# Squared distance as a polynomial of one logarithm in a hyperbolic attention stage, and first moments over four sequences

## The edit

In the hyperbolic stage the squared distance is a polynomial of degree five in one logarithm (a product of the logarithm and a quartic, which is made of two squares): ScalarE reads SI with a logarithm and makes two squares, VectorE joins them in two passes, and GpSimd clamps the logarithm. The factor of a head moves from the square to the exponential and into the query operand. Head dimensions are ordered so that stacks are read from device memory in longer runs, and Euclidean and inner parts have separate semaphores and separate transfers. Small GpSimd operations with one scalar get a second. The second transposed copy moves from VectorE to ScalarE, and the order and distances of the parts change. In the narrow stages the first moments cover four sequences and the rest is taken two frames later on GpSimd.

```diff
-    EARLY, LATE = slice(0, 2 * TT), slice(2 * TT, NT)
+    EARLY, LATE = slice(0, FRONT * TT), slice(FRONT * TT, NT)
...
-                        if not later:
+                        if not later and f + 1 == 0:
...
-                moments_vector(dve, g, st, 1e-5, 2 * TT, tiles=EARLY)
+                moments_vector(dve, g, st, 1e-5, FRONT * TT, tiles=EARLY)
...
+def squared_distance():
+
+
+    k1, k2, k3, k4, k5 = 4.00001350, 6.66555728e-01, 4.47391060e-02, -1.92458138e-03, -1.49317483e-04
+    q = np.array([1.0, k4 / k5, k3 / k5, k2 / k5, k1 / k5])
+    at = min((r.real for r in np.roots(np.polyder(q)) if abs(r.imag) < 1e-9), key=lambda r: r)
+    c2 = np.polyval(q, at)
+    rest, _ = np.polydiv(q - np.array([0, 0, 0, 0, c2]), np.array([1.0, -2 * at, at * at]))
+    a1 = rest[1] / 2
+    return float(a1), float(rest[2] - a1 * a1), float(-at), float(c2), float(-1 / k5)
...
-    LAG_D, LAG_E, LAG_T, LAG_V = 2, 3, 5, 6
+    LAG_X, LAG_E, LAG_P, LAG_T, LAG_V = 1, 2, 3, 4, 5
...
+        LRING, CRING, ZRING, YRING = 2, 2, 4, 2
+        logs, held = sb("logs", [P, LRING, HC * T]), sb("held", [P, CRING, HC * T])
+        zz, yy = sb("zz", [P, ZRING, HC * T]), sb("yy", [P, YRING, HC * T])
...
-        jobs = Jobs([(0, 1, "x", 0, 2), (1, 0, "f", 0, 2), (1, 2, "f", 1, 2), (2, 1, "s", 0, 1), (2, 2, "u", 0, -1),
-                     (3, 1, "s", 1, 1), (3, 2, "w", 0, -1), (4, 1, "o", 0, -1), (6, 1, "u", 1, -1),
+        jobs = Jobs([(0, 1, "x", 0, 2), (0, 2, "s", 0, 1), (1, 0, "f", 0, 2), (1, 2, "f", 1, 2), (2, 2, "u", 0, -1),
+                     (3, 0, "w", 0, -1), (3, 2, "s", 1, 1), (4, 1, "o", 0, -1), (6, 1, "u", 1, -1),
...
+                def bounce(j, kind):
+
+                    par, read = j % 2, (e_ready, i_ready)[kind]
+                    sp.wait_ge(parts_ready[kind], j + 1)
+                    sp.wait_ge(st_in[par][kind], (j // 2) * 16 * NIN)
+                    for half in range(2):
+                        sp.dma_start(scr[par, kind, half].rearrange("a p t -> p a t"),
+                                     parts[:, par, kind, :, half * T:(half + 1) * T]).then_inc(parts_out[kind], 16)
+                    sp.wait_ge(read, (j - 1) * UN)
+                    sp.wait_ge(parts_out[kind], 32 * (j + 1))
+                    for i in range(NBLK):
+                        r = 16 * i
+                        sp.dma_start(qst[par][kind][r:r + 16, :, :],
+                                     scr[par, kind, 0, QPART[i]].rearrange("(r c) t -> r c t", c=NPAIR)
+                                     ).then_inc(st_in[par][kind], 16)
+                        for hh in range(2):
+                            src = scr[par, kind, 1, KPART[i]].rearrange("(h d c) t -> h d c t", h=2, d=8)
+                            sp.dma_start(kst[par][kind][r + 8 * hh:r + 8 * hh + 8, hh, :, :], src[hh]
+                                         ).then_inc(st_in[par][kind], 16)
+
+                for j in range(NB):
                     for kind in range(2):
-                        sp.dma_start(scr[par, kind].rearrange("a p n -> p a n"), parts[:, par, kind, :, :]
-                                     ).then_inc(parts_out, 16)
-                    if not first:
-                        sp.wait_ge(e_ready, used_n)
-                    sp.wait_ge(parts_out, out_n)
-                    for kind in (1, 0):
-                        for i in range(NBLK):
-                            r = 16 * i
-                            sp.dma_start(qst[par][kind][r:r + 16, :, :],
-                                         scr[par, kind, QPART[i], :, 0:T].rearrange("(c r) t -> r c t", r=16)
-                                         ).then_inc(st_in[par], 16)
-                            for hh in range(2):
-                                src = scr[par, kind, KPART[i], :, T:2 * T].rearrange("(c h d) t -> h d c t", h=2, d=8)
...
-                    tt(parts[:, par, k, 1, :], resid[:, k, :], zero[:, 0:1].broadcast_to([P, 2 * T]), ALU.add
-                       ).then_inc(part_step, 1)
+                    nc.gpsimd.tensor_scalar(parts[:, par, k, 1, :], resid[:, k, :], 0.0, 1.0, ALU.add, ALU.mult
+                                            ).then_inc(part_step, 1)
...
+                def by_dim(x):
+                    return x.rearrange("p (k d c) -> p k d c", d=8, c=NPAIR)
+
+                def per_pair(x, k):
+                    return x.rearrange("p (k c) -> p k c", c=NPAIR).unsqueeze(2).broadcast_to([P, k, 8, NPAIR])
...
-                        for k in range(NSERIES - 1, NSERIES - 4, -1):
-                            c(nc.gpsimd.tensor_scalar(fl(gz), fl(gz), C[k], None, ALU.add))
+                        c(nc.gpsimd.tensor_scalar(fl(z), fl(z), -MASKED, 1e-8, ALU.min, ALU.max))
+
+                        c(nc.gpsimd.tensor_scalar(fl(gz), fl(z), C[NSERIES], C[NSERIES - 1], ALU.mult, ALU.add))
+                        c(nc.gpsimd.tensor_tensor(fl(gz), fl(gz), fl(z), ALU.mult))
+                        for k in range(NSERIES - 2, NSERIES - 4, -1):
+                            c(nc.gpsimd.tensor_scalar(fl(gz), fl(gz), C[k], 1.0, ALU.add, ALU.mult))
...
-                def argument(b, u):
+                def hold(b, u):
 
                     if not exists(b, u, 0):
                         return
                     n, nk = UN * b + u, keys(u) * P * HC
-                    pool.wait_ge(root_ready, n + 1)
-                    x = ww[:, u % WRING, 0:nk]
-                    nc.gpsimd.tensor_tensor(x, x, dd[:, u % DRING, 0:nk], ALU.add).then_inc(arg_ready, 1)
-
-                pool.wait_ge(setup, 10)
+                    pool.wait_ge(log_ready, n + 1)
+                    pool.wait_ge(dist_ready, n - CRING + 1)
+                    nc.gpsimd.tensor_scalar(held[:, n % CRING, 0:nk], logs[:, n % LRING, 0:nk], -MASKED, LEAST, ALU.min, ALU.max
+                                            ).then_inc(held_ready, 1)
...
-                        argument(b, u)
-                        if u in (2, 3) and not last:
-                            split_parts(b + 1, par ^ 1, u - 2)
+                        if u in (1, 4) and not last:
+                            split_parts(b + 1, par ^ 1, u // 4)
...
-                def root(b, u):
+                def logarithm(b, u):
+
                     if not exists(b, u, 0):
                         return
                     n, nk = UN * b + u, keys(u) * P * HC
-                    x = ww[:, u % WRING, 0:nk]
-                    act.wait_ge(u_ready, n + 1)
-
-                    nc.scalar.activation(x, x, ACT.Ln).then_inc(log_ready, 1)
+                    act.wait_ge(i_ready, n + 1)
+                    act.wait_ge(held_ready, n - LRING + 1)
+                    nc.scalar.activation(logs[:, n % LRING, 0:nk], SI[:, 0:nk], ACT.Ln, scale=0.5,
+                                         bias=consts[:, 0:1]).then_inc(log_ready, 1)
+
+                def two_squares(b, u):
+
+                    if not exists(b, u, 0):
+                        return
+                    n, nk = UN * b + u, keys(u) * P * HC
+                    x = logs[:, n % LRING, 0:nk]
                     act.wait_ge(log_ready, n + 1)
-                    nc.scalar.activation(x, x, ACT.Exp, scale=0.5).then_inc(root_ready, 1)
-
-                def distance(b, u):
-                    if not exists(b, u, LAG_D):
-                        return
-                    sq_, v, n, nk, _ = unit(b, u, LAG_D)
-                    x = ww[:, v % WRING, 0:HC * nk]
-                    t, c = v // NC, v % NC
-                    act.wait_ge(arg_ready, n + 1)
-                    nc.scalar.activation(x, x, ACT.Ln, bias=one[:, 0:1]).then_inc(acosh_ready, 1)
-                    act.wait_ge(acosh_ready, n + 1)
-                    if v == 0:
-                        act.wait_ge(front, sq_ * STEPS + STEPS_SA)
-                    for h in range(HC):
-                        y = x[:, h * nk:(h + 1) * nk]
-                        sa = SA[:, bass.ds(sq_ * TT + t, 1), HC * c + h:HC * c + h + 1].rearrange("p a b -> p (a b)")
-                        ins = nc.scalar.activation(y, y, ACT.Square, scale=sa)
-                    ins.then_inc(dist_ready, 1)
+                    act.wait_ge(high_ready, n - ZRING + 1)
+                    nc.scalar.activation(zz[:, n % ZRING, 0:nk], x, ACT.Square, bias=consts[:, 1:2])
+                    act.wait_ge(quartic_ready, n - YRING + 1)
+                    nc.scalar.activation(yy[:, n % YRING, 0:nk], x, ACT.Square, bias=consts[:, 2:3]
+                                         ).then_inc(squares_ready, 1)
 
                 def exponentials(b, u):
-                    if not exists(b, u, LAG_E):
-                        return
-                    sq_, v, n, nk, _ = unit(b, u, LAG_E)
-                    r = v % PRING
-                    act.wait_ge(low_ready, n + 1)
+                    if not exists(b, u, LAG_P):
+                        return
+                    sq_, v, n, nk, _ = unit(b, u, LAG_P)
+                    r, t, c = v % PRING, v // NC, v % NC
```

(122 more changed lines are left out.)

132 lines of the change are left out of this document (63 added, 69 removed).

## The computation

```python
def expmap0(u):                                  # u: [..., 8]
    u0, us = u[..., :1], u[..., 1:]
    nomin = sqrt(maximum(-u0 * u0 + sum(us * us), 1e-08))
    space = (sinh(nomin) * u / nomin)[..., 1:]
    return concatenate([sqrt(1.0 + sum(space * space)), space])

def hyperbolic_attention(x, ...):                # x: [16, 256, 128], H = 16 heads of D = 8
    spikes = sigmoid(x @ Wimp.T + bimp) > threshold
    alpha = sigmoid(x @ Walpha.T + balpha)       # per token and head
    q, k, v = heads(x @ Wqkv.T + bqkv)
    scores_euclid = q @ k.T / sqrt(D)
    qn, kn = (t / maximum(norm(t), 1e-12) * sigmoid(qk_scale) * 1.5 for t in (q, k))
    q_hyp, k_hyp = expmap0(qn), expmap0(kn)
    inner = -q_hyp[..., :1] @ k_hyp[..., :1].T + q_hyp[..., 1:] @ k_hyp[..., 1:].T
    dist = arccosh(maximum(-inner, 1.0 + 1e-06))
    scores_hyper = -(dist * dist) / (softplus(log_k) + 1e-06)
    scores = (1 - alpha) * scores_euclid + alpha * scores_hyper
    attn = softmax(causal(scores)) * spikes
    return (attn @ v) @ Wout.T + bout

x = x + hyperbolic_attention(layernorm(x))
x = x + ffn(layernorm(x))                        # attention with rotary tables, then experts
x = x + attn_b(layernorm(x))                     # causal, 16 heads of 8
x = x + ffn(layernorm(x))
x = x + attn_a1(layernorm(x))                    # causal, 16 heads of 64
x = x + qlora(layernorm(x))
x = x + attn_b1(layernorm(x))                    # causal, 16 heads of 8, with biases
x = x + qlora(layernorm(x))
```

## Baseline

| what | before |
|---|---|
| median of 3 executions | 3614.17 us (3610.62 to 3614.93) |
| the profiled execution | 3615.27 us, its span 3613.6 us |
| TensorE busy, mean granted clock | 2761.8 us, 0.874 |
| VectorE busy | 2358.4 us |
| ScalarE busy | 1930.4 us |
| GpSimd busy | 1902.7 us |
| hyperbolic stage | to about 960 us of the span |

### Profiler output for the unedited kernel

One profiled execution on the slowest core, in us unless ns is written; L12 is line 12 of the kernel. 1 busy time (PEld: TensorE's weight loads), 2 busy tenths in 40 slices (PEclk: granted clock), 3 DMA queues, 4 the chain that ended last, 5 costly groups with the idle time before them and its releaser, 6 DMA issues. The chain is left out here.

```text
span 3613.6 us, 66912 instructions
## 1 busy us (share of the span) xinstructions
PE 2761.8 (76%) x21298; PEld 1713.8 (47%) x21298; DVE 2358.4 (65%) x5596; ACT 1930.4 (53%) x4611; POOL 1902.7 (53%) x2717
## 2 busy tenths in 40 slices
PE   1566556666558879858857887979999999758877
PEld 0343333343324446524433445646767777634446
DVE  2677777777557748845636765876566666556655
ACT  0788888888626641125525662104455444525546
POOL 5777777777644311055554422116555555765547
PEclk9967776667679989969968998989999999869989
DMA  2222222122033300034313320010000000024310
GB/s 56 43 37 53 43 37 53 43 37 53 10 72 71 71 25 1 3 74 75 69 36 70 72 50 21 1 41 1 0 0 0 0 0 0 14 49 75 75 37 25
DMA packets 166252, 135.17 MB, mean 37 GB/s; under 512 B 24720, under 2 KB 150480, under 8 KB 165712
## 3 DMA queue, kind: packets, MB, share of 16 engines
q1 hardware_dynamic: 165968, 131.65, 18.1%
HBM read 90.14 MB, written 39.85 MB: 36 GB/s over the span
## 5 line engine op out<-in xcount | busy, mean ns | idle before, releaser
L754 DVE TENSOR_REDUCE s_negmax<-s_S 128x4 f32<-128x1024 f32 (+1 forms) x512 | 549.8, 1087 | 259.9 <-PE s_S L630 130.7
L688 ACT ACTIVATE s_probsT<-s_S 128x1024 f32<-128x1024 f32 (+1 forms) x512 | 466.6, 918 | 331.2 <-PE s_S L651 328.7
L1516 POOL TENSOR_TENSOR s_ww<-s_ww,s_dd 128x512 f32<-128x512 f32 (+1 forms) x128 | 249.0, 1946 | 178.0 <-ACT s_ww L1705 174.3
L957 POOL TENSOR_TENSOR s_probs<-s_probs,s_rinv 128x512 f32<-128x512 f32 (+1 forms) x128 | 188.4, 1472 | 249.2 <-DVE s_rinv L1211 246.6
L224 POOL TENSOR_TENSOR rstd<-rstd,neghalf 128x8 f32<-128x8 f32 (+3 forms) x36 | 76.3, 2120 | 409.6 <-DVE rstd L206 344.5
L1100 ACT ACTIVATE s_probs<-s_S,s_negmax 128x256 f32<-128x256 f32 (+1 forms) x512 | 209.5, 434 | 146.4 <-DVE s_negmax L1201 146.4
L526 POOL TENSOR_SCALAR_AFFINE_SELECT s_probsT<-s_probsT 128x512 f32<-128x512 f32 x256 | 162.5, 639 | 235.6 <-ACT s_probsT L688 233.1
L2043 PE MATMUL s_Y<-s_w,s_hid 128*128 128x512 f32 x512 | 230.3, 592 | 0.0
L651 PE MATMUL s_S<-s_qst,s_kst 51*128 51x256 bf16 (+1 forms) x2048 | 187.9, 264 | 48.8 <-DVE s_negmax L754 28.7
L1201 DVE TENSOR_REDUCE s_negmax<-s_S 128x4 f32<-128x512 f32 (+1 forms) x128 | 122.4, 956 | 133.2 <-PE s_S L1043 130.1
L1732 ACT ACTIVATE s_probs<-s_probs,s_low 128x256 f32<-128x256 f32 (+1 forms) x512 | 189.7, 441 | 29.7 <-DVE s_low L1870 29.7
(11 more groups left out here) (331 smaller groups left out, 7460.9 us busy)
## 6 DMA issues: line engine op xcount, KB each, us to landing
s_kst<-scratch SPq DMA_DIRECT2D x1152, 32.0 KB
scratch<-s_parts SPq DMA_DIRECT2D x128, 192.0 KB, 2.3
s_qst<-scratch SPq DMA_DIRECT2D x768, 32.0 KB
scratch<-s_parts SPq DMA_DIRECT2D x32, 384.0 KB, 3.1
s_qst<-scratch SPq DMA_DIRECT2D x192, 64.0 KB
X<-x SPq DMA_DIRECT2D x4, 512.0 KB, 6.2
s_qst<-s_mT SPq DMA_DIRECT2D x128, 12.0 KB
s_w<-moe_w SPq DMA_DIRECT2D x2, 1024.0 KB, 5.0
```

Source lines behind the costliest of these rows:

```text
L688: nc.scalar.activation(probsT[:, p % PRING, :, 0:n], scores_view("e", p)[:, :, 0:n], ACT.Exp).then_inc(exp_done, 1)
L754: v_.tensor_reduce(out=negmax[:, j % 2, t, :, 2 * c4:2 * c4 + 2], in_=view, axis=AX, op=ALU.max, negate=True).then_inc(max_ready, 1)
L957: nc.gpsimd.tensor_tensor(pr, pr, rinv[:, r, :].unsqueeze(2).broadcast_to([P, HC, nk]), ALU.mult).then_inc(norm_done, 1)
L1516: nc.gpsimd.tensor_tensor(x, x, dd[:, u % DRING, 0:nk], ALU.add).then_inc(arg_ready, 1)
```

## Forecast, written ahead of the run

VectorE was to bound the hyperbolic stage at 42 us a sequence, 49 with idle time; 5 us less over 16 sequences gives 80 us, plus some 5 us from the narrow stages: 3529 us, range 3470 to 3585.

## Timing with the edit

The edit saved 2.6% of the run time.

| what | before | changed |
|---|---|---|
| median | 3614.28 us (3610.62 to 3614.93, 4 runs) | 3519.96 us (3506.56 to 3534.68, 4 runs) |
| ratio, 95% interval | | 0.9743 (0.9720 to 0.9765) |
| profiled execution, its span | 3615.27, 3613.6 us | 3534.68, 3532.9 us |
| start of the first narrow stage in the span | 978.3 us | 903.9 us |
| from there to the end | 2635.3 us | 2629.0 us |

The kernel is 94 us faster by the medians. The profiled execution of the changed kernel is the slowest of its four, so the traces differ by 80.7 us: 74.4 in the hyperbolic stage (4.65 us for each of sixteen sequences) and 6.3 in all that follows.

The account below looks back on a forecast made before the run.

Parts of the forecast that it names:

- the engine forecast as the limit: Hyperbolic stage: VectorE becomes the limit at 42 us a sequence.
- ScalarE's work: Hyperbolic stage: busy time falls from 429 to about 345 us, losing per-head squares (63.1 and 46.0), gaining a copy (25.2).
- VectorE was forecast to stay near 387 us: Hyperbolic stage: one wide pass costs 1.55 us instead of 1.22, narrow ones and shifts as much again; the copy leaves.
- The share of idle time: Hyperbolic stage: the limiting engine keeps its present idle share, so a sequence takes 42 / 0.86 = 49 us, 5 less.
- the scores now stand ahead of the transposed copy: On VectorE: TensorE's next transposes and products wait for that copy, so a sequence won't run at 42 us.
- the loop named as the strongest danger: Products, scores, copy and transposes outlast a unit, 6.90 us against 6.76 over 128 units; three engines wait in turn, about 3632 us.
- TensorE's wait for stacks: Hyperbolic stage, ten sequence starts: most of the 41.2 us goes, through longer runs and two separate halves.
- GpSimd's pass: Hyperbolic stage: the 2.60 us wide pass leaves the chain between two ScalarE passes, becoming a two-scalar operation guessed at half.
- The narrow stages: Four narrow stages: taking in more tiles first spares a stall in their fill for a later start, some 5 us, a guess.

## Review

### Why the prediction was right

The forecast was 3529 us, the time is 3520, and a sequence of the hyperbolic stage takes 49.4 us where 49 were forecast. So near a hit is partly luck: the engine forecast as the limit was the wrong one, and two of the numbers behind the sum were off, in opposite directions.

The main cause of the measured outcome is ScalarE's work in the hyperbolic stage, which sets the time of a sequence there. It was busy 46.4 us of 54.1 in a sequence and is busy 40.1 of 49.4 after the change. In the kernel before, with the per-head squares alone left out, the time was 3545.5 against 3611.2 us, and the next stage started at 906.7 us; the whole change brings it from 978.3 to 903.9. In the changed kernel, with squares of the same length added on ScalarE alone, it was 3704.6 against 3520.0 us: 10.4 us more a sequence for 10.9 us more of busy time on ScalarE. Those squares stood ahead of the exponentials, on the chain described below, so amount and place of the work aren't parted by it.

- ScalarE's work was forecast to fall from 429 to about 345 us for 74 units, 37.3 a sequence. This term was mis-sized: it is 40.1. Head by head an exponential takes 589 ns for 494 (481 for 388 on 128 elements), since it reads a scale as well as a bias from memory, 3.0 us in a sequence, and the wide squares with a bias take 1147 and 1134 ns where the exponential without one took 1057. These are lengths of single instructions, and neighbours overlap (four exponentials of 589 ns span 2.07 us), so their sums come out above ScalarE's busy time. "ScalarE: Activation LUTs" of the Trainium skill, in the section on what ACT_TABLE_LOAD costs, states about 93 ns for each operand given as a pointer; the trace agrees, with 589 - 494 = 95 and 481 - 388 = 93 ns. With a constant in place of that scale an exponential took 497 ns and the kernel 3504.8 us.
- VectorE was forecast to stay near 387 us for 74 units, 42 a sequence, and so to become the limit in ScalarE's place. This step failed: it does 38.7 us of work in a sequence, less than ScalarE. Each of its two wide passes was taken at 1.55 us, the mean of the old two-input pass, but they take 1.23 and 1.40; the squares for the norms fell from 1268 to 682 ns.
- The share of idle time was taken from the kernel before, 0.14. For ScalarE it is 0.19. That the scores now stand ahead of the transposed copy, so that TensorE waits for that copy, was the wrong reason: TensorE's transposes wait for exponentials, 88.3 us in 61 waits of the 500 us. What ScalarE itself waits for is told below the timeline. Nor did the loop named as the strongest danger, products, scores, copy and transposes longer than a unit of 6.76 us, come about: a unit takes 6.17 us. The two errors cancel: 40.1 / 0.81 is 49.5, as 42 / 0.86 is 49.

The timeline of the changed kernel shows that chain, start and length in us:

```profile
577.10 2.07 ACT L1750 ACTIVATE s_probs<-s_probs,s_shift,s_SA 128x256 f32<-128x256 f32 x4
...
579.07 0.67 ACT L1724 ACTIVATE s_logs<-s_SI,s_consts 128x512 f32<-128x512 f32 x1
...
579.22 1.61 PE L1605 MATMUL s_PT<-ident,s_probs 128*128 128x128 f32 x8 [2.39 <-ACT s_probs L1750]
...
580.48 1.23 DVE L1894 SCALAR_TENSOR_TENSOR s_zz<-s_zz,s_held 128x1024 f32<-128x1024 f32 x1
580.63 0.63 PE L1614 MATMUL s_SE<-s_kst,s_qst 96*128 96x512 bf16 x1
...
580.87 0.60 ACT L1760 ACTIVATE s_probsT<-s_PT 128x512 f32<-128x512 f32 x1 [1.13 <-PE s_PT L1605]
...
581.69 0.42 PE L1617 MATMUL s_SE<-maskb,identb 128*128 128x256 bf16 x1
...
581.98 0.71 ACT L1737 ACTIVATE s_yy<-s_logs,s_consts 128x512 f32<-128x512 f32 x1
...
582.27 0.41 DVE L1911 CUSTOM_DVE_ANT_0 s_probs<-s_zz,s_SE 128x256 f32<-128x256 f32 x1
...
583.42 2.06 ACT L1750 ACTIVATE s_probs<-s_probs,s_shift,s_SA 128x256 f32<-128x256 f32 x4
```

The exponentials run from 577.10 to 579.17 us; at once TensorE transposes (it had been idle for 2.39 us), then come the products of scores, whose last ends near 582.11, then VectorE's scores at 582.27. On ScalarE the copy waits 1.13 us for the transposes, the squares follow, and the next exponentials begin at 583.42, behind the three passes of the next unit. So ScalarE's own order closes a ring in which it waits too.

This ring is the smaller part of ScalarE's idle time. Its waits in the 500 us: 39.9 us for inner products, 23.4 us for VectorE's norms in a sequence's front, 19.8 us for the transposes. The first has another origin, twice in each sequence. TensorE's products with the values of a new query tile wait for ScalarE to copy out the results of the tile before, and that copy stands behind the exponentials:

```profile
516.27 1.63 ACT L1750 ACTIVATE s_probs<-s_probs,s_shift,s_SA 128x128 f32<-128x128 f32 x4
...
517.81 0.57 ACT L1768 ACTIVATE s_osb<-s_O 128x512 f32<-128x512 f32 x1
...
518.53 0.66 PE L1651 MATMUL s_O<-s_probsT,s_vp 128*32 128x128 f32 x8 [4.66 <-ACT s_osb L1768]
...
519.12 1.04 PE L1614 MATMUL s_SI<-s_kst,s_qst 96*128 96x512 bf16 x2
...
520.19 1.11 ACT L1724 ACTIVATE s_logs<-s_SI,s_consts 128x1024 f32<-128x1024 f32 x1 [1.81 <-PE s_SI L1614]
```

TensorE waits 4.66 us for that copy, makes the next inner products only then, and ScalarE's logarithm waits 1.81 us for them. TensorE's waits of this kind come to 66.9 us in 20, where they came to 21.5 us in 9 in the kernel before, and each of ScalarE's 20 waits for inner products follows one of them. That is 3.9 us a sequence of the 9.2 in which ScalarE stands idle; no run moved the copy, so what an earlier copy would bring is not shown.

Less work on ScalarE no longer counts in full: of 3.0 us a sequence taken off the exponentials 1.0 came back by the medians and 1.6 by the traces.

- TensorE's wait for stacks, the parts of queries and keys that come back from device memory, was forecast to go for the most part, and did, from 41.2 us at ten starts to 3.5. It was worth nothing: in the kernel before, with the later stacks not read at all, the ratio was 0.9992 (0.9983 to 1.0002), and VectorE waited for GpSimd's pass in its stead, 44.1 us for 12.9. TensorE had slack there, ScalarE hardly. Without the per-head squares the same removal brought some 5 us, with intervals that overlap.
- GpSimd's pass was guessed at half of 2.60 us; it takes 1.14, beside ScalarE's squares.
- The narrow stages were forecast to bring some 5 us. Their part of the change alone, put into the kernel before, measured 4.6 us (ratio 0.9990, 0.9981 to 0.9999): a fill shorter by 7.2 us in the first of them, of which 2.5 us were left at the start of the next.

What stays open: leaving out the squares takes 11.0 us off ScalarE's busy time in a sequence (46.4 to 35.4) and the change 6.3 (46.4 to 40.1), yet both end at 49.4 us, the one with VectorE at 0.87 of the time and its two-input pass grown to 2.32 us, the other with no engine above 0.81. The order of the parts, the chain without GpSimd's pass and VectorE's shorter passes weren't separated. The medians differ by 94 us and the traces by 81; the 13 us between them lie in the changed kernel's scatter, and its two faster executions had a mean granted clock of 0.899 and 0.900, the two slower 0.891 and 0.886. That the clock is the cause wasn't tested.

### What to carry to other kernels

Size a change by the work of the engine that has the least idle time in that stage, and check with one run that leaves out a piece of it: a wait of another engine that is plain in the profile (here 41 us of 500) may be worth nothing. An operand of its own for each row isn't free on ScalarE; count it when a factor is folded from one instruction into another. When the leading engine's work has come near to that of the next, look at what stands last in its program order and who waits for it, and at what the leading engine itself waits for: here the largest of its waits goes back to a copy of 0.57 us that stands behind its own exponentials.

### What the runs showed of the hardware

A two-scalar operation of GpSimd on 128x1024 takes 1.14 us in the mean where the addition of two tiles took 2.60, and on 128x64 the two-scalar steps of the series take 243 or 244 ns in the median where those with one scalar took 371.

VectorE's passes with two inputs in on-chip memory and GpSimd's operations take longer when they meet. From the same timeline as above:

```profile
580.63 1.25 POOL L1505 TENSOR_TENSOR s_gz<-s_gz,s_z 128x64 f32<-128x64 f32 x1
...
582.30 0.32 POOL L1505 TENSOR_TENSOR s_gz<-s_gz,s_z 128x64 f32<-128x64 f32 x1
...
584.54 3.32 POOL L1513 TENSOR_TENSOR s_ops<-s_F,s_rn 128x256 f32<-128x256 f32 x2
...
585.64 1.64 DVE L1894 SCALAR_TENSOR_TENSOR s_zz<-s_zz,s_held 128x1024 f32<-128x1024 f32 x1
```

GpSimd's small product takes 0.32 us at 582.30, when VectorE reads score products from TensorE's buffers, and 1.25 us at 580.63, beside VectorE's wide pass that ran from 580.48 to 581.71. VectorE's pass, 1.23 us there, takes 1.64 us at 585.64, beside GpSimd's two operations from 584.54 on. In the kernel before, with GpSimd reading two tiles for 2.60 us at a time, the two-input pass took 1.55 us in the mean, and the squares of the norms 1268 ns against 682 after. With ScalarE's per-head squares left out of that kernel the same pass took 2.32 us in the mean: 1.23 us at 513.07 us of that trace, and 3.10 us at 522.67, beside GpSimd's pass that ran from 522.33 to 524.69. "SBUF — State Buffer" of the Trainium skill, in the section on who interferes with whom, states that a VectorE instruction with two inputs there contends with a GpSimd instruction that reads there. The trace agrees, by the 1.25 us against 0.32; no run here changed that alone.

Eight transposes of 128x128 on TensorE took 1.61 us at 579.22 and 1.09 us at 585.54 in the changed kernel. The granted clock was 0.63 from 579.20 to 580.85 us and 1.00 from 585.50 to 586.65, and 0.75 in the mean of the 500 us. They stand on the chain, so the clock can bear on the time of this stage too; no run here set it apart.
